# The sync queue issues each transfer of expert weights when its slot is free, with no wait for another transfer's landing

**Profile.** The page is one execution under the profiler, slowest core; times in us unless marked ns, Lnnn a source line. Parts: engine busy times, 40 slices in busy tenths (PEclk is TensorE's granted clock), DMA queues, the critical chain, the costliest instruction groups (busy, mean ns, idle before and its releaser), DMA issues.

```text
span 754.4 us, 9834 instructions
## 1 busy us (share of the span) xinstructions
PE 653.9 (87%) x3508; PEld 317.8 (42%) x3508; DVE 272.3 (36%) x666; ACT 156.7 (21%) x312; POOL 139.7 (19%) x129
## 2 busy tenths in 40 slices
PE   5887999999998777999999999999978988987740
PEld 1334455444444433444554545544434434533310
DVE  1796577888888574111121111111201201100100
ACT  1023423423422422111112121221111111111000
POOL 1022102202202202122121221221212111211110
PEclk9898999999999887899999999999999999999965
DMA  9791262121032524799999999999999999999845
GB/s 298 249 374 52 68 245 77 27 66 39 26 110 90 180 83 130 243 392 360 344 379 332 354 369 337 369 357 351 352 361 321 336 378 330 310 362 347 288 105 104
DMA packets 45048, 186.64 MB, mean 247 GB/s; under 512 B 5547, under 2 KB 5675, under 8 KB 40275
## 3 DMA queue, kind: packets, MB, share of 16 engines
q1 hardware_dynamic: 35043, 161.99, 59.6%
q0 software_dynamic: 9968, 24.14, 13.7%
HBM read 169.20 MB, written 18.87 MB: 249 GB/s over the span
## 4 chain that ended last, share of the span: by engine, by line
DMA 47%; PE 35%; DVE 8%; issue 5%; ACT 2%; POOL 1%; SPq 0%; DVEq 0%; POOLq 0%; ACTq 0%
PE bank L1217 14%; DMA ring<-in_w_rest 11%; DMA ring<-in_w_up 11%; DMA ring<-in_w_down 11%; DMA ring<-in_w_gate 9%; PE bank L1484 4%; PE bank L1351 4%; PE bank L1231 4%; PE bank L1506 3%; DMA wmem<-in_w_down 2%; PE bank L1212 1%; DMA H<-in_w_gate 1%; DVE work L1000 1%; DVE work L903 1%; PE bank L1316 1%
## 5 line engine op out<-in xcount | busy, mean ns | idle before, releaser
L1484 PE MATMUL bank<-ring,work 128*64 128x352 f32 x704 | 117.5, 486 | 17.9 <-DMA ring<-in_w_up 8.6
L1217 PE MATMUL bank<-wmem,work 128*120 128x512 f32 x256 | 117.9, 617 | 5.6 <-DVE work L906 3.0
L573 POOL DMA_INDIRECT out<-work,list_out x32 | 51.0, 1593 | 283.5 <-ACT work L784 128.2
L1175 DVE COPY work<-bank 128x256 f32<-128x256 f32 x32 | 13.6, 425 | 244.6 <-PE bank L1492 244.6
L1484 PEld LDWEIGHTS bank<-ring,work 128*64 128x64 f32 x704 | 54.4, 144 | 83.8 <-issue 59.3
L1351 PE MATMUL bank<-wmem,work 128*120 128x352 f32 x256 | 82.6, 476 | 0.0
L1217 PEld LDWEIGHTS bank<-wmem,work 128*120 128x120 f32 x256 | 47.4, 190 | 66.6 <-issue 60.8
L1506 PE MATMUL bank<-ring,work 128*64 128x512 f32 (+1 forms) x264 | 65.5, 633 | 10.2 <-DMA ring<-in_w_rest 8.3
L532 POOL TENSOR_TENSOR work<-work,seen 120x480 f32<-120x480 f32 x32 | 38.0, 1219 | 177.6 <-ACT work L665 177.6
L1351 PEld LDWEIGHTS bank<-wmem,work 128*120 128x120 f32 x256 | 47.3, 190 | 27.1 <-issue 3.4
L1231 PE MATMUL bank<-wmem,work 128*120 128x512 f32 x112 | 55.5, 628 | 1.0 <-DVE wmem L855 1.0
(11 more groups left out here) (136 smaller groups left out, 645.9 us busy)
## 6 DMA issues: line engine op xcount, KB each, us to landing
ring<-in_w_gate SPq DMA_DIRECT2D x22, 1408.0 KB, 9.8
ring<-in_w_up SPq DMA_DIRECT2D x22, 1408.0 KB, 10.0
ring<-in_w_down SPq DMA_DIRECT2D x22, 1024.0 KB, 12.4
H<-in_w_gate SPq DMA_DIRECT2D x10, 1408.0 KB, 10.0
H<-in_w_up SPq DMA_DIRECT2D x10, 1408.0 KB, 10.1
wmem<-in_w_down SPq DMA_DIRECT2D x10, 1024.0 KB, 12.5
ring<-in_w_rest SPq DMA_DIRECT2D x22, 384.0 KB, 10.3
work<-in_x SPq DMA_DIRECT2D x8, 480.0 KB, 5.5
```

The source lines that it names most:

```text
L573: nc.gpsimd.indirect_dma_start(out=out, out_offset=bass.IndirectOffsetOnAxis(ap=list_out[:, q:q + 1], axis=0), in_=ys[q], in_offset=None, ...
L1217: ins = pe.matmul(b[0:TILE, 0:cols], of[:, c, :], w[:, c, :], start=(c == 0), stop=(c == n - 1))
L1484: ins = pe.matmul(bank[b][CAP * h:CAP * h + CAP, 0:I], xgT[i][:, c, CAP * h:CAP * h + CAP], w[:, h, c, :], start=(c == 0), stop=(c == KH - 1))
```

**Old kernel.**

- time, median of 3 runs: 752.38 us (751.08 to 754.44)
- the profiled execution's own time: 756.16 us
- its span in the trace: 754.4 us
- TensorE matmul busy: 653.9 us (87%)
- TensorE weight load busy: 317.8 us (42%)
- VectorE, ScalarE, GpSimd busy: 272.3, 156.7, 139.7 us
- moved by DMA: 186.64 MB, of it 161.99 MB on the queue of the sync engine
- the chain that ended last: DMA 47%, TensorE 35%, VectorE 8% of the span

**Computes.**

```python
topk_w, topk_i = jax.lax.top_k(scores, K)            # K = 6 of E = 64 experts
...
g = jnp.einsum('ech,ehi->eci', buf, w_gate)          # w_gate, w_up: 64 x 512 x 352
u = jnp.einsum('ech,ehi->eci', buf, w_up)
y = jnp.einsum('eci,eih->ech', jax.nn.silu(g) * u, w_down)   # w_down: 64 x 352 x 512
out_slots = y[flat_i, slot] * (flat_w * valid)[:, None]
return out_slots.reshape(T, K, H).sum(axis=1)
...
shared = jax.nn.silu(hidden_states @ sw_gate) * (hidden_states @ sw_up) @ sw_down
```

**Modification.** The transfers of pairs 3 to 31 lose their waits for an earlier transfer's landing. Before, gate(p) waited for up(p-1), up(p) for down(p-2), down(p-1) for rest(p-2), and rest(p-1) for gate(p): each for the one issued three places before it. The waits for the slot's earlier reader stay, and so does the order of issue. TensorE's own waits for the pieces stay as well.

```diff
             def gate_and_up(pair):
                 done(sp, g_mm, pair - SLOTS)
-                if pair > SLOTS:
-                    landed(sp, 1, pair - 1)
                 piece(sp, pair % SLOTS, 0, pair)
                 done(sp, u_mm, pair - SLOTS)
-                if pair > SLOTS + 1:
-                    landed(sp, 2, pair - 2)
                 piece(sp, pair % SLOTS, 1, pair)
 
             def down(pair):
                 done(sp, y_mm, pair - SLOTS)
-                if pair > SLOTS:
-                    landed(sp, 3, pair - 1)
                 piece(sp, pair % SLOTS, 2, pair)
-                if pair + 1 < EPAIRS:
-                    landed(sp, 0, pair + 1)
                 piece(sp, pair % SLOTS, 3, pair)
```

**Effect.** Slower: a run takes 0.93% more time than it did.

The changed kernel takes 756.89 us (median of 20 runs, 748.88 to 765.29), the kernel before 751.43 us (median of 20, 740.51 to 757.95). The ratio is 1.0093, with a 95% interval of 1.0067 to 1.0120: about 7 us slower. The profiled execution of the changed kernel took 759.15 us, with a span of 757.4 us, so the two traces differ by only 3.0 us.

A forecast was written before the change was run, and what follows sets the result against it. The prediction took the weights' DMA transfers to bound the experts' part. Of 9.4 us in three underfilled stretches it credited the tail with 3 to 4 us and the others with half: about 6 us off, 746 us, range 735 to 757 us.

The forecast's parts named there:

- DMA bounds the experts' part: From about 320 to 723 us: the weights' transfers set the pace, engines busy at 1.02 to 1.04 almost throughout, 340 to 370 GB/s.
- the sync queue waited almost only for landings: Sync queue: single pieces' landings cost 79.9, 65.6 and 63.6 us, against 17.6 and 13.4 us for TensorE to free slots.
- three transfers under way keep the engines full: Experts' part: going from three transfers to up to eight under way moves little by itself, since three already fill the engines.
- a deeper queue lands each piece at about the same moment: Weights' transfers: order of issue and bytes stay, so queueing more of them leaves landing times about unchanged.
- The gain of 6 us from filling idle stretches and the tail: Three stretches where engines weren't full, together 9.4 us: the tail credited 3 to 4 us, the other two half.
- three stretches in that sum: 560 to 580, 640 to 660 and 700 to 720 us, at 308, 315 and 275 GB/s: worth 2.6, 2.3 and 4.5 us.
- the gain of 3 to 4 us at the tail: 700 to 720 us: final down piece and last remainder, queued earlier, follow directly, saving 3 to 4 us.
- The way to the other side: Experts' part: eight queued transfers let engines drift apart, TensorE's waits grow by 11 us: 763 us; slower by over 0.5%: 0.18.
- Its other half: Tokens' gathers and scatters are delayed by eight queued transfers; no size of its own, part of the 11 us towards 763 us.

**Why the prediction was wrong.**

The prediction was 746 us, faster; measured were 756.89 us against 751.43, ratio 1.0093. The main cause: without waits for landings the 16 DMA engines, which share each transfer, drift apart, and every transfer has landed only when the slowest of them is done. In the last piece the first and last engine finish 0.4 us apart before the change and 19.0 us apart after it (3.2 and 17.4 us in the same piece of pair 22). With one of the four waits put back, and that only in each fourth pair, the spread of the last piece was 2.6 us and the kernel took 746.55 us against 749.81, 0.9948 of the time before.

- That DMA bounds the experts' part, and that the sync queue waited almost only for landings, held. After the change it waits for no landing of weights at all.
- That three transfers under way keep the engines full, so that there is little to win, held too: the share was 1.02 to 1.04 in nearly all stretches before and is so from 340 to 700 us after.
- The step that failed: "a deeper queue lands each piece at about the same moment". It took a transfer for one thing that lands in order. The median time from issue to landing rose from 10.0 to 31.5 us for up pieces. Part of that is only the earlier issue, but part is drift, which the busy share cannot show: all engines are busy, the fast ones with pieces that TensorE needs later. TensorE's idle time ahead of its matmuls on expert weights rose from 36.4 to 45.7 us; with one wait in each fourth pair it was 33.3 us.
- The gain of 6 us from filling idle stretches and the tail did not come. One of the three stretches in that sum, 640 to 660 us, had a share of 1.02 already: it was slow, not idle. The emptiest on the way, 560 to 580 us, was filled (0.92 to 1.03). But counted from the first expert matmul, the last piece was done at 419.2 us in the mean over the engines and at 427.6 us on the last one, against 421.5 and 421.7 us before, and 415.0 and 416.7 us with one wait in each fourth pair. With the waits left out for the last three pairs alone the kernel took 753.09 us against 749.81 (1.0039, interval 0.9996 to 1.0083), so the gain of 3 to 4 us at the tail was not found either.
- The way to the other side that the prediction named, that queued transfers "let the engines drift apart" and TensorE's waits grow by 11 us, is what happened: they grew by 9.3 us, and the time by some 7 us. Its other half, that the tokens' gathers and scatters come later, was small and is not the cause: their median from issue to landing rose from 8.8 and 8.9 us to 9.8 and 9.7, but was 9.4 and 9.3 us with one wait in each fourth pair, in a kernel that was no slower. This way to the other side was given too small a chance, since no row before shows a drift: the old waits cut it off every few microseconds.
- That depth itself, or an issue held up by a full queue, is the cost was tested and fell. With one wait in each fourth pair a piece still landed 23.0 us after its issue (mean of the last six pairs; 30.5 in the changed kernel, 10.1 before), 42 weight issues still took over 1 us (62 in the changed kernel), and the kernel was not slower. With a wait at pairs 11, 19 and 27 alone the landing came after 26.3 us, and the kernel took 750.5 us against 749.55, 1.0018 (0.9984 to 1.0052). How much of the loss falls at the end, where the fast engines have nothing left, and how much on the way is not settled by the times: a single wait at pair 27 gave a ratio of 1.0035, with an interval of 0.9999 to 1.0071. The traces, single executions, show much of it on the way: some 120 us before the last weights landed, the slowest engine was done with the same piece at 307.1 us from the first expert matmul in the changed kernel, and at 300.3 us with one wait in each fourth pair.

**What to carry to other kernels.**

A wait for an earlier transfer's landing can look like pure loss in a queue's list of waits and still do work: it holds the 16 engines together, so that they finish the oldest piece first. Here it was needed rarely: one wait in each fourth pair, some 57 us apart, held the spread to at most 8.0 us, and the kernel was 0.5% faster than with four in each pair (interval 0.2% to 0.9%). Before such waits are taken out, look at the 16 raises of a transfer's semaphore, not at the DMA share: the share stays at 1.03 while the spread grows from 2 to 21 us.

**What the runs showed of the hardware.**

The drift is steady: the spread of one piece grows from 2.1 us (pair 4, landed at 343 us) to 21.2 us (pair 28, landed at 696 us), about 5 us in 100. The trace does not number the engines. Its 16 times for the last piece show one far ahead (707.9, the next at 713.8) and two far behind (726.3 and 726.9, the next at 722.0). The Trainium skill, "DMA: Bandwidth & Descriptors", section "Why a DMA increments its semaphore by 16 and not by 1", says that the engines of one transfer finish independently and that only the full count means that all has landed; the trace agrees, with 19.0 us between first and last. The same page, section "Latency and other measured facts", says that two of the engines, 7 and 15, are usually slower than the others in traces, and guesses at a cause that lies with transfers issued by GpSimd, here the gathers and scatters. The two laggards would fit in number, but no run here shows which engines they are, nor why they lag.

Drift also goes with dearer packets. The sync queue's packets (35043 of them, 161.99 MB, in both) took 59.6% of 16 engines' span before and 60.9% after, by the pages:

```profile
q1 hardware_dynamic: 35043, 161.99, 60.9%
```

That is 0.596 x 754.4 = 450 us and 0.609 x 757.4 = 461 us per engine, 2.6% more for the same bytes. With a wait in each fourth pair it was 0.605 x 747.7 = 452 us. From 450 to 575 us a packet of that queue took 242 and 245 ns in the mean in the two kernels without a wait up to there (the changed one and the one with waits from pair 24 on). In the four with one wait in each, each fourth or each eighth pair, or with four up to pair 28, it took 231 to 233 ns. So it goes with the drift and not with the depth alone. Why packets take longer when the engines are out of step was not tried.

Each issue of weights on the sync queue took 0.33 to 0.69 us in the experts' part of the kernel before. When the changed kernel's transfers were some 30 us from issue to landing, single issues took up to 9.04 us. With a wait in each fourth pair 42 such issues took over 1 us, and the kernel was not slower for it; the queue issues nothing else in that part.
